# Half of the destination one-hots on VectorE, another order of GpSimd's list around the fourth power, two residual additions behind another wait

## The edit

Sixteen of the 32 `oh` (chunks 0 to 15) move from GpSimd to VectorE, eight ahead of the copy of `probT` and eight behind `oT`; TensorE and ScalarE wait for both parts. GpSimd makes 28 selections ahead of power 4 instead of 16, and the last four behind the first four `ac_lo`. The second transfer of `src_i` waits for four up-projection blocks instead of 16. The additions behind power 5 wait for both halves of `rst` instead of `hn`: the first, and with it those behind it in GpSimd's list.

```diff
+OH_DVE = 16
+SEL_FIRST = 28
@@ SyncE
-            sp.wait_ge(up_mm, F0B)
+            sp.wait_ge(up_mm, 4)
             sp.dma_start(src_i[1][:, :], srow_d[E // 2:E].partition_broadcast(128)).then_inc(in_srow[1], 16)
@@ GpSimd
             pool.wait_ge(proj_mm, 1)
-            for c in range(EC):
+            for c in range(OH_DVE, EC):
                 pool.tensor_scalar(oh[:, c, :], iota_row[:, :], end_f[:, 1, c:c + 1], None,
                                    ALU.is_equal).then_inc(oh_ready, 1)
...
             for c in range(EC // 2):
+                select(c)
+            pool.wait_ge(in_srow[1], 16)
+            for c in range(EC // 2, SEL_FIRST):
                 select(c)
             root(4)
...
-            pool.wait_ge(in_srow[1], 16)
             for c in range(EC):
...
-                if c % 3 < 2 and EC // 2 + c // 3 * 2 + c % 3 < EC:
-                    select(EC // 2 + c // 3 * 2 + c % 3)
+                if SEL_FIRST + c < EC:
+                    select(SEL_FIRST + c)
             root(5)
 
-            pool.wait_ge(h_ready, 5)
+            pool.wait_ge(rst_ready, 2)
             pool.tensor_tensor(xs[:, :], xs[:, :], brow[:, 2, :], ALU.add).then_inc(hb2_ready, 1)
@@ ScalarE and TensorE, ahead of the first use
-            act.wait_ge(oh_ready, EC)
+            act.wait_ge(oh_dve, OH_DVE)
+            act.wait_ge(oh_ready, EC - OH_DVE)
@@ VectorE
+            def scatter_onehot(cs):
+
+                for c in cs:
+                    dve.tensor_scalar(oh[:, c, :], iota_row[:, :], end_f[:, 1, c:c + 1], None,
+                                      ALU.is_equal).then_inc(oh_dve, 1)
+
+            dve.wait_ge(v_mm, 1)
+            scatter_onehot(range(0, OH_DVE // 2))
             dve.wait_ge(probT_mm, 1)
...
+            scatter_onehot(range(OH_DVE // 2, OH_DVE))
             tpw_out(range(T_ATTN, T_PROJ))
             dve.wait_ge(proj_mm, 1)
```

More of the change, by code:

```diff
@@ L227, in gnn_stack @@
         lift_mm, lift_ready = sem("lift_mm"), sem("lift_ready")
-        gsel_ready, oh_ready, ysel_ready = sem("gsel_ready"), sem("oh_ready"), sem("ysel_ready")
+        gsel_ready, oh_ready, oh_dve, ysel_ready = sem("gsel_ready"), sem("oh_ready"), sem("oh_dve"), sem("ysel_ready")
         y0_in, y0_pool = sem("y0_in"), sem("y0_pool")
@@ L1020, in scatter @@
                           skip_group_check=True).then_inc(scattered, 1)
-            pe.wait_ge(oh_ready, EC)
+            pe.wait_ge(oh_dve, OH_DVE)
+            pe.wait_ge(oh_ready, EC - OH_DVE)
             for c in range(EC + LAG):
```

## The computation

```python
edge_index = jnp.stack([src, dst])
h = jnp.maximum(_layernorm(x), 0.0); x = x + _L0_gnn_ref(h, edge_index, ...)   # graph transformer
h = jnp.maximum(_layernorm(x), 0.0); x = x + _L1_gnn_ref(h, edge_attr_4, edge_attr_8, edge_index, ...)
h = jnp.maximum(_layernorm(x), 0.0); x = x + _L2_gnn_ref(h, ..., src, dst)     # sum of neighbours, 2-layer MLP
h = jnp.maximum(_layernorm(x), 0.0); x = x + _L3_gnn_ref(h, edge_index, ...)   # 2-layer MLP, sum of neighbours
```

```python
p1 = w1 * s0 * y0
p2 = (w2 * s0)[:, :, None] * y1[:, None, :]
p3 = w3[:, :, None] * s1 * y0[:, None, :]
p4 = w4 * jnp.einsum('eum,em->eu', s1, y1) / SQRT3
msg0 = jax.ops.segment_sum(jnp.concatenate([p1, p4], axis=-1), receiver, num_segments=num_nodes)
```

## The kernel as it stood

| | |
|---|---|
| runs | 190.79 us median of 3 (189.75 to 191.16) |
| span of the profiled execution, first to last instruction | 187.9 us (its own time outside the span is not listed) |
| PE / PEld busy | 171.4 us (91%) / 129.5 us (69%) |
| DVE, ACT, POOL busy | 143.0 us (76%), 119.7 us (64%), 110.9 us (59%) |
| POOL `oh` (L345) | 32, together 26.7 us |
| POOL `gsel` (L352) | 32, together 19.9 us |

### One profiled run, no edit

One profiled execution on the slowest core, in us unless ns is written; L12 is line 12 of the kernel. 1 busy time (PEld: TensorE's weight loads), 2 busy tenths in 40 slices (PEclk: granted clock), 3 DMA queues, 4 the chain that ended last, 5 costly groups with the idle time before them and its releaser, 6 DMA issues. The chain is left out here.

```text
span 187.9 us, 3375 instructions
## 1 busy us (share of the span) xinstructions
PE 171.4 (91%) x937; PEld 129.5 (69%) x939; DVE 143.0 (76%) x392; ACT 119.7 (64%) x308; POOL 110.9 (59%) x132
## 2 busy tenths in 40 slices
PE   7999996999989999994679699999999998699994
PEld 2344795767669999983547477777777766389962
DVE  0699998922397988770789899999999975796351
ACT  2345880756379777665298599999999951077300
POOL 2179200000099999999959599999997770730010
PEclk9958999699999999999699999999999999999998
DMA  6999204999940000060000000099200000000001
GB/s 112 423 411 405 54 3 129 424 424 429 417 192 2 0 3 0 0 228 0 0 0 2 0 0 0 14 356 425 101 0 0 3 0 0 0 3 2 0 0 56
DMA packets 4011, 21.70 MB, mean 115 GB/s; under 512 B 717, under 2 KB 1485, under 8 KB 2062
## 3 DMA queue, kind: packets, MB, share of 16 engines
q1 hardware_dynamic: 3822, 21.26, 29.1%
q10 hardware_dynamic: 176, 0.27, 0.6%
HBM read 21.27 MB, written 0.26 MB: 115 GB/s over the span
## 5 line engine op out<-in xcount | busy, mean ns | idle before, releaser
L369 POOL TENSOR_TENSOR ac_lo<-prod,ac_hi 128x512 fp32r<-128x512 f32 x32 | 41.0, 1282 | 10.4 <-ACT ac_hi L480 10.4
L321 POOL TENSOR_TENSOR rstd<-ve,neghalf 128x1 f32<-128x1 f32 x6 | 3.8, 634 | 57.6 <-DVE ve L544 57.6
L474 ACT ACTIVATE ysel<-oh,cols 128x128 f32 (+1 forms) x96 | 31.3, 393 | 0.0
L1009 PE MATMUL bank<-ysel,prod 128*128 128x384 f32 x64 | 26.0, 487 | 1.9 <-DVE prod L749 1.9
L402 ACT ACTIVATE tpw<-bank 128x512 f32<-128x512 f32 x29 | 15.5, 612 | 18.6 <-PE bank L858 18.6
L345 POOL TENSOR_SCALAR oh<-iota_row,end_f 128x128 fp32r<-128x128 f32 x32 | 26.7, 852 | 0.0
L480 ACT ACTIVATE ac_hi<-prod 128x512 fp32r<-128x512 f32 x32 | 20.1, 628 | 5.5 <-DVE prod L746 3.9
L352 POOL TENSOR_SCALAR gsel<-src_i,iota_p 128x128 fp32r<-128x128 int32 x32 | 19.9, 630 | 0.0
L857 PE MATMUL bank<-w4hi,stk 128*128 128x512 f32 x32 | 15.6, 486 | 4.3 <-DVE tpw L591 4.3
L1011 PEld LDWEIGHTS bank<-oh,prod 128*128 128x128 f32 x64 | 12.1, 189 | 8.5
L746 DVE TENSOR_TENSOR prod<-bank,tpw 128x384 f32<-128x384 f32 x32 | 17.4, 543 | 0.0
(11 more groups left out here) (172 smaller groups left out, 421.6 us busy)
## 6 DMA issues: line engine op xcount, KB each, us to landing
w<-in_w SPq DMA_DIRECT2D x8, 1024.0 KB, 11.9
l2w<-in_l2w SPq DMA_DIRECT2D x2, 2048.0 KB, 9.8
wqk<-in_wqk SPq DMA_DIRECT2D x1, 2048.0 KB, 9.0
src_i<-in_srow SPq DMA_DIRECT2D x2, 1024.0 KB, 13.3
wv<-in_wv SPq DMA_DIRECT2D x1, 1024.0 KB, 11.1
wout<-in_wout SPq DMA_DIRECT2D x1, 1024.0 KB, 14.5
brow<-in_brow SPq DMA_DIRECT2D x1, 768.0 KB, 12.5
xs<-in_x SPq DMA_DIRECT2D x1, 256.0 KB, 4.7
```

The source lines that it names most:

```text
L369: pool.tensor_tensor(ac_lo[b][:, :], prod[b][:, 1:5, :].rearrange("p q u -> p (q u)"), ac_hi[b][:, :], ALU.subtract).then_inc(ac_left, 1)
L474: last = act.activation(ysel[k][:, m, :], one, ACT.Copy, scale=y_of(c, m + 1))
L1009: pe.matmul(P[7][:, 0:384], p[:, 0, :], ysel[k][:, :, :].rearrange("p m n -> p (m n)"), start=first, stop=last, skip_group_check=True)
```

## On the chip

The kernel now needs 2.7% less time.

| | before | after |
|---|---|---|
| median of the runs | 190.7 us (4 runs, 189.75 to 191.16) | 184.39 us (4 runs, 183.92 to 185.51) |
| span of the profiled execution | 187.9 us | 182.6 us |
| `oh` on GpSimd / on VectorE | 32, 26.7 us / none | 16, 14.2 us / 16, 3.3 us |

The ratio on record is 0.973, with a 95% interval of 0.968 to 0.978; the two medians alone give 0.967. The forecast was 188.1 us with a range from 185.4. The direction was right. The size was too small: 2.7 us forecast, 6.3 between the medians, 5.3 between the spans of the two traces.

The account below looks back on a forecast made before the run. No engine bounds it everywhere: the span is a chain of stages with three places where engines wait. Terms -2.4 - 0.3 - 1.0 - 0.2 + 1.2 = -2.7 us took 190.8 to 188.1 us, range 185.4 to 190.0.

Parts of the forecast that it names:

- The stall ahead of the message loop: Before `nscale`: 12 selections left instead of 16 at 79.76, so the fourth power and all behind come 2.4 us earlier.
- Rival C: Selections beside the MLP also take 0.6 us, so the whole 5.56 us stall goes; 185.0 us, chance 0.07.
- Rival D: Index transfer lands late and holds the fourth power; slower if landing after about 82.5; chance 0.06.
- The clock behind it: TensorE's clock after the shorter stall: 0.74 us gained at full clock, nothing at half; 0.3 us taken.
- The late multiplication: Message loop start: added selection delays `ac_lo` 3, so the second late y0 multiplication is not held; 1.0 us gained.
- Rival B: The second late y0 multiplication is still held and the loop gives nothing; 189.3 us, chance 0.25.
- The one-hots on VectorE and the index transfer: Sixteen one-hots lie in VectorE's idle time, eight taking 1.7 us; the transfer lands by 73; both cost nothing.
- The rest of the loop: Later chunks lose their selections; TensorE waits for products only 0.7 us elsewhere; 0.2 us gained, between 0 and 0.7.
- The residual additions: Tail: freeing `cnt_n` gains 1.0 us, but additions collide with VectorE's splits before the first `hid_lo`; 1.2 us lost net.
- Rival A: The additions do not hold VectorE; the tail gains 1.3 us instead of losing 1.2; 185.6 us, chance 0.20.

Follow-up runs that it names:

- tail_back: The changed kernel with only the residual additions' wait put back to the norm's first half, as before the change; 185.4 us, ratio 0.962 to 0.985.
- tail_cnt: The changed kernel with the three residual additions waiting for `cnt_n` alone, not both halves of `rst`; 184.21 us, ratio 0.961 to 0.972.
- gap: The changed kernel with its last four selections behind `ac_lo` of chunks 0, 1, 3 and 4, none between 2 and 3; 186.46 us, one run.
- tail_late: The changed kernel with the three residual additions waiting until the fourth `hid_lo` is made; 183.64 us, ratio 0.956 to 0.970.
- sel21: The changed kernel with 21 selections instead of 28 ahead of power 4, the other 11 behind the first 11 `ac_lo`; 182.81 us, ratio 0.958 to 0.975.
- oh_only: The changed kernel with GpSimd's old selection order (16 ahead of power 4) and the residual additions' old wait; 185.42 us, ratio 0.969 to 0.980.
- tail_only: The kernel before with only the residual additions' wait changed, to both halves of `rst`; 188.4 us, ratio 0.984 to 0.995.

## Review

### Why the prediction was right or wrong

**The stall ahead of the message loop: as forecast**, -2.30 for -2.4. The argument was that selections beside the MLP cost what the one-hots do. The 17th selection starts at 79.2 in the changed kernel; the forecast's 79.76, less the 0.57 us that this execution was early, is 79.19. The closest check is the kernel before: its last 16 one-hots had a median of 746 ns (595 to 1047), and the 16 selections that stand there now have 748 (599 to 1048). The other 12 took 7.34 us, 0.61 each. Rival C is out: the wait is 3.26, not 0. Rival D is out as well: nothing on GpSimd waits for the index transfer between 66.65 and 86.54.

**The clock behind it: as forecast in size**, -0.25 for -0.3, but by luck: the forecast was a middle of two cases, and what came was neither. The clock still fell behind the shorter pause (TensorE had stood 2.03 us), only later, so that the last path matmuls ran at full clock (granted clock in the third number from the right):

```profile
88.00:90.00 2.00, 1.59 (x5) 0.85 0.00 0
90.00:92.00 2.00, 2.00 (x6) 0.50 0.00 0
```

Four other kernels have the same code up to there. In tail_back the clock fell as here (4.24 us), in tail_cnt a little later (3.83); in gap and tail_late it didn't fall there, and the stage took 3.76: those are the 0.74 us that the prediction named for full clock.

**The late multiplication: as forecast**, -1.03 for -1.0, and by the mechanism named, since gap, with the selection taken from that one place, gave the hole back. Rival B is out.

**The one-hots on VectorE and the index transfer: as forecast**, nothing. Eight took 1.66 us for an estimate of 1.7.

**The rest of the loop: a term that was mis-sized**, 0.2 forecast with a bound of 0.7, 0.80 measured. The step was "TensorE waits for products only 1.9 - 1.24 = 0.7 us elsewhere". That counts one line's waits, those for VectorE's products. The page of before has another line, in which TensorE waits 1.1 us for `ac_lo` (0.8 after; its weight loads for it wait 2.4 before and 1.8 after), and the gain came by these waits, at the loop's end. The page row, then the end of the loop, before (L1019, L369) and after (L1033, L373):

```profile
L1019 PE MATMUL bank<-ac_lo,oh 128*128 128x512 f32 x32 | 13.3, 415 | 1.1 <-POOL ac_lo L369 1.0
...
153.74 0.51 PE L1019 MATMUL bank<-ac_lo,oh 128*128 128x512 f32 x1
...
154.19 1.27 POOL L369 TENSOR_TENSOR ac_lo<-prod,ac_hi 128x512 fp32r<-128x512 f32 x1 [0.50 <-ACT ac_hi L480]
...
149.14 0.40 PE L1033 MATMUL bank<-ac_lo,oh 128*128 128x512 f32 x1
...
149.24 1.27 POOL L373 TENSOR_TENSOR ac_lo<-prod,ac_hi 128x512 fp32r<-128x512 f32 x1 [0.41 <-ACT ac_hi L484]
```

In both traces the last scatter starts 0.05 us behind the end of the last `ac_lo` (155.51 and 150.56). GpSimd's turn in the loop fell from 1.79 us on average to 1.75, so that the last `ac_lo` starts 50.18 us behind the fifth message before and 49.38 after: the 0.80. TensorE did not go faster in the middle. From its fifth scatter of `ac_lo` to its 29th it needs 43.25 us before and 43.15 after, some 1.8 for a chunk in both. Its last three chunks, which have no gathers beside them, follow after 1.33, 1.67 and 1.77 us before, since `ac_lo` comes late, and after 1.32, 1.33 and 1.42 now: 0.70 of the 0.80. In sel21, with its seven longer turns of GpSimd, the 24 chunks take 43.67 and the last three 4.35 instead of 4.07. I had GpSimd's turn in rows of before (an `ac_lo` of 1.28, a selection of 0.60) and didn't add them.

**The residual additions: the step that failed**, +1.2 forecast, -0.4 measured in two pairs of kernels. The first half of it held: `cnt_n` went from 1.28 to 0.28 us. The second half, "GpSimd's three need 4.1 us from 163.75 and VectorE's pieces between them some 1.2, so the first `hid_lo` ends near 169.1", did not. Counted from the start of power 5 that end would be 8.0 us; it was 6.06 in the changed kernel and 6.72 before. Two things were wrong. Only one of the three instructions had to be through before the first `hid_lo`: the second was still running and the third began behind it. And I had priced the three alike. The two additions, with two tensor inputs each, held VectorE to their end (the cast of 1.50 us ends at 160.88, the addition at 160.60); `un`, with one tensor and a column, did not: the split that began 0.33 us into it took 1.06 and ended 0.35 before it, and `hid_lo` at 161.90 ran through in its usual 0.28. So the collision costs 0.96 instead of the 0.34 that remain of before's 1.34 when the 1.0 of `cnt_n` is taken off: 0.6 more, and not 2.2.

Rival A came nearer: it asked for a wait of TensorE under 0.4 us for the first `hid_lo`, which was 0.42, and for a tail 1.3 shorter. That price was only reached when the additions stood where VectorE has slack: tail_late has -1.34. The Trainium skill (SBUF — State Buffer, Who interferes with whom) gives the shared pair of ports to whichever of the two issues first, for its whole instruction. The trace agrees for the two additions, on `cnt_n` before and on the cast and the second `hid_lo` after (1.37 us). For `un` beside a split the measurement differs: both run on, the split in 1.06 us instead of 0.69 and `un` in 1.74 instead of 1.57 (1.09 and 2.13 in tail_late), and the measurement decides.

**The total.** Of the 2.6 us between forecast and measured span, 1.6 are the tail, 0.6 the loop, and 0.57 the first stage, less 0.1 of the other terms. The median is lower by another 1.1 us, since 2.9 us were assumed outside the span and 1.8 were found in this profiled execution (184.4 for 182.6). The 2.9 came of setting the span of one execution against the median of several. In every run of the kernel before whose span is on record the time outside is 1.75 to 1.91 us, so that a span of 187.9 goes with a time near 189.7, and not with 190.8.

### What to carry to other kernels

Where the instructions of one engine hold those of another, place them where nobody waits for what they hold: the same three additions cost TensorE 1.34, 0.96 or 0 us here, by what stood beside them. In a loop that passes through four engines, add up each engine's list for one turn and follow the last turn to its end: a TensorE that reads busy throughout the middle, with the same pace before and after, still ended 0.8 us earlier because what its last chunks waited for came earlier. Count the waits of every line, not of one. And a hole on TensorE may cost more than its length: price it once with the clock staying full and once with it falling, and look at the later holes together with the first.

### What the runs showed of the hardware that I had not expected

The granted clock falls behind some holes and not behind others of the same length. The hole at the late multiplication (1.2 us) was followed by 0.50 in gap and oh_only, and by full clock in both traces of the kernel before and in tail_only, where the longer pause that ends at 91.04 had already been followed by 0.50. The hole at `cnt_n` was followed by 0.50 in oh_only and not in tail_back or before. The fall in the loop cost TensorE the same in both kernels: from its fifth scatter of `ac_lo` to its 29th 44.77 us in gap and in oh_only, against 43.15 and 43.25 where the clock stayed full. In oh_only half of this came back in the last three chunks, since `ac_lo` was ready by then, and the stage is 0.8 longer; in gap it is 1.6. The fall in the tail cost 1.25. What decides whether the clock falls stays open.

The moment of the fall around 30 to 38 us moves between executions, and with it all that follows: `xr` started 3.4 us earlier in one trace than in another, with nothing changed up to the V projection. Two kernels are better compared from a common instruction than by their spans.
